# A gated cross-attention block: another opening, ternary weights made from transposed tiles, and another order of work in the last batch

## The diff under test

In the opening, the loads of x and of the two biases are issued from ScalarE's queue, nine throw-away products run on TensorE before the first transposes (`WARM`), UC is split in UB and UC, and the order of the list is another. ScalarE now copies the transposed weights, spreads the biases (`replicate`), rounds the context (`c_hi`) and scales tb1 and tb2. The row terms are computed later (ahead of score tile 3), straight into `r`, and GpSimd converts the last two mask tiles once they are done. W1 and W2 are transposed raw, and VectorE compares them with the thresholds as it takes them out of PSUM, in two instructions for each; ScalarE sums |W2|. The reciprocal square root begins with two dependent steps in place of three. In all batches ScalarE runs gelu within PSUM and then writes the high part itself, and VectorE only subtracts. In the last batch O0, Y0, the pieces of the second layer norm and F1, F2 and Y1 stand at other places. The loops over the batches are written out on every engine.

```diff
-PRO = ["WqT", "WkT", "M", "UC", "X0", "X1", "C0", "C1", "Q0", "C2", "Q1", "C3", "C4", "C5", "C6",
-       "C7", "S1", "WvT", "Wvo", "bvo"]
-
-PRO_SCORES = {"C5": [0], "C7": [1, 2, 3, 4], "S1": [5], "WvT": [6, 7]}
+PRO = ["WqT", "WkT", "M", "X0", "X1", "UB", "C0", "C1", "Q0", "Q1", "C2", "C3", "UC", "C4", "C5",
+       "C6", "C7", "WvT", "Wvo", "S1", "bvo"]
+
+PRO_SCORES = {"C3": [0], "C5": [1], "C7": [2, 3, 4], "WvT": [5], "Wvo": [6], "S1": [7]}
+
+WARM = 9
...
-LAST_TAIL = ["H0", "O1", "H1", "H2", "H3", "F0", "Y1", "F1", "F2", "F3", "H4", "H5", "H6", "H7",
+LAST_TAIL = ["H0", "O1", "H1", "H2", "H3", "F0", "F1", "F2", "Y1", "F3", "H4", "H5", "H6", "H7",
              "F4", "F5", "F6", "F7"]
-
-FIRST_SCORE = {12: ["A0"], 13: ["A1"]}
-FIRST_KEY = [{1: ["A2", "A3"], 8: ["S2"]},
-             {3: ["B0"], 5: ["B1", "B2", "B3", "O0"]}]
+LAST_KEY = {2: ["O0"], 9: ["Y0"]}
+GELU_AT = 5
+
+FIRST_KEY = [{2: ["A0"], 3: ["A1"], 4: ["A2"], 6: ["A3"]},
+             {0: ["S2"], 3: ["B0"], 5: ["O0"], 6: ["B1"], 8: ["B2"], 10: ["B3"]}]
...
-LAST_LN2_TAIL = ("O1", "O1", "O1")
-
-
-
-TERN1_AT = (9, 10)
-W2_SUM_AT = (6, 7)
-TERN2_AT = (8, 9)
-TERN3_AT = (0, 1)
+LAST_LN2_TAIL = ("O1", "H1", "H2")
+
+
+
+W2_SUM_AT = 11
...
-            batch(0)
-            with sp.Fori(1, BATCH - 1) as b:
+            for b in range(BATCH):
...
-            def ternarise(half):
-
-                w, t = weight_half(half)
-                pool.wait_ge(tern_minus, half + 1)
-                nc.gpsimd.tensor_tensor(t, t, w, ALU.add).then_inc(tern_sum, 1)
-                pool.wait_ge(tern_sum, half + 1)
-                nc.gpsimd.tensor_tensor(w, w, t, ALU.subtract).then_inc(tern, 1)
-
             def batch(b):
                 at = Batch(b)
+                if at.first:
+
+                    pool.wait_ge(r_ready, 1)
+                    for t in (2, 3):
+                        pool.wait_ge(mask_loaded[t], 16)
+                        nc.gpsimd.tensor_scalar(mbias[:, t, :], mask_i[t][:], 0, MASKED,
+                                                ALU.is_equal, ALU.mult).then_inc(mask_far, 1)
                 split_context(b)
...
-            pool.wait_ge(raw_loaded, 32)
-            for piece in range(4):
-                k, n = key_tiles(piece)
-                nc.gpsimd.tensor_copy(c_hi[0:n, k, :], raw[0:n, k, :]).then_inc(c_hi_ready, 1)
...
+                elif name == "UB":
+                    pe.wait_ge(qk_bias_loaded, 32)
+                    for col in range(DC):
+                        for e in range(DC):
+                            ins = nc.tensor.matmul(ps[:, col:col + 1],
+                                                   wT[:, 1, e, col * P:(col + 1) * P],
+                                                   bqc[:, e:e + 1], start=e == 0, stop=e == DC - 1)
...
-                    pe.wait_ge(tern, i // 2 + 1)
+                    pe.wait_ge(w1_loaded, 16)
...
+                for _ in range(WARM):
+                    nc.tensor.matmul(acc[0][:, 0:P], ident[:], ones[:], start=True, stop=True)
...
+            def sum_of_w2():
+
+                act.wait_ge(w2_loaded, 16)
+                nc.scalar.activation(w2abs[:], w2raw[:], ACT.Abs,
+                                     accum_out=wsum[:, 1:2]).then_inc(wsum_ready, 1)
+
+            def replicate(i, column):
+
+                for e in range(DC):
+                    ins = nc.scalar.activation(rep[:, i, e, :], ones[:], ACT.Identity,
+                                               scale=column[:, e:e + 1])
+                ins.then_inc(rep_ready, 1)
...
+                h, g = divmod(i, 4)
                 name = f"H{i}"
+                ps = e_ps[at.bank(name)]
                 act.wait_ge(e_full, at.use(name) + 1)
-                if i >= 4:
-
-                    act.wait_ge(e_free, at.use(f"H{i - 4}") + 1)
                 for j in range(2):
-                    f = 2 * (i % 4) + j
-                    ins = nc.scalar.activation(hid[:, i % 4, j * D:(j + 1) * D],
-                                               e_ps[at.bank(name)][:, j * D:(j + 1) * D],
+                    f = 2 * g + j
+                    ins = nc.scalar.activation(ps[:, j * D:(j + 1) * D], ps[:, j * D:(j + 1) * D],
                                                ACT.Gelu, bias=b1c[:, f:f + 1])
-                ins.then_inc(e_hi, 1)
+                ins.then_inc(h_gelu, 1)
+
+                act.wait_ge(h_gelu, at.b * 8 + (i + 1))
+                nc.scalar.activation(
+                    pt_hi[:, 2 * g:2 * g + 2, 2 * h * P:2 * (h + 1) * P],
+                    ps[:].rearrange("p (f q) -> p f q", f=2), ACT.Identity).then_inc(e_hi, 1)
...
+                        if at.first and h == 0 and k == W2_SUM_AT:
+                            sum_of_w2()
+                        if at.last and h == 1 and k == GELU_AT:
+                            nc.scalar.activation(gwarm[:], ones[:, 0:1], ACT.Gelu)
...
+            load_x(act, xl, 0, xl_loaded)
+            load_column(act, bqc, bq, qk_bias_loaded)
+            load_column(act, bkc, bk, qk_bias_loaded)
             for i, name in enumerate(PRO):
+                if name in ("WqT", "WkT", "WvT"):
+                    w = ("WqT", "WkT", "WvT").index(name)
+
+                    act.wait_ge(e_full, i + 1)
+                    nc.scalar.activation(wT[:, w, :, :],
+                                         e_ps[i % EB][:].rearrange("p (e r) -> p e r", e=DC),
+                                         ACT.Identity).then_inc(e_free, 1)
...
-                    if n == 1:
-                        sum_of_w1()
+                    if n == 2:
+                        for piece in range(4):
+                            context_high(0, piece)
                     if n == NCH:
                         exps(0, 0, 0)
                         exps(0, 0, 1)
+                        sum_of_w1()
...
+            act.wait_ge(gate_ready, 1)
+            nc.scalar.activation(tb2[:], tb2[:], ACT.Identity, scale=tg[:, 1:2]).then_inc(tb_ready, 1)
+            act.wait_ge(e_free, PRO.index("bvo") + 1)
+            nc.scalar.activation(tb1[:], tb1[:], ACT.Identity, scale=tg[:, 0:1]).then_inc(tb_ready, 1)
...
-                elif kind == "A":
-                    ins = nc.vector.tensor_copy(w1T[:, i % 2, (i // 2) * 512:(i // 2 + 1) * 512],
-                                                ps[:])
-                elif kind == "B":
-                    ins = nc.vector.tensor_copy(w2T[:, 2 * i:2 * i + 2, :],
-                                                ps[:].rearrange("p (f d) -> p f d", f=2))
+                    nc.vector.tensor_scalar(thr[:, 0:1], wmean[:], 0.5, None, ALU.mult)
+                    ins = nc.vector.tensor_scalar(thr[:, 1:2], wmean[:], -0.5, None, ALU.mult)
+                elif kind in "AB":
+
+                    if name == "A0":
+                        dve.wait_ge(e_free, PRO.index("S1") + 1)
+                    elif name == "B0":
+                        dve.wait_ge(r_ready, 2)
+                        dve.wait_ge(e_free, Batch(0).use("S2") + 1)
+                    else:
+                        dve.wait_ge(e_free, Batch(0).use(f"{kind}{i - 1}") + 1)
+                    below = junk[:].rearrange("p a d -> p (a d)")
+                    link(nc.vector.tensor_scalar(below, ps[:], thr[:, 1:2], None, ALU.is_lt))
+                    dst = (w1T[:, i % 2, (i // 2) * 512:(i // 2 + 1) * 512] if kind == "A" else
+                           w2T[:, 2 * i:2 * i + 2, :].rearrange("p f d -> p (f d)"))
+                    ins = nc.vector.scalar_tensor_tensor(out=dst, in0=ps[:], scalar=thr[:, 0:1],
+                                                         in1=below, op0=ALU.is_gt,
+                                                         op1=ALU.subtract)
...
-                link(nc.vector.tensor_scalar(var[:], mv[:, :, 1], EPS, None, ALU.add))
-                nc.vector.tensor_scalar(scaled[:, 0, :], var[:], NEWTON_W, None, ALU.mult)
-                nc.vector.tensor_scalar(scaled[:, 1, :], var[:], HALLEY_W, None, ALU.mult)
-                link(nc.vector.tensor_scalar(rt[:].bitcast(I32), var[:].bitcast(I32), 1, None,
-                                             ALU.logical_shift_right))
-                link(nc.vector.tensor_scalar(rs[:].bitcast(I32), rt[:].bitcast(I32), -1.0,
-                                             float(RSQRT_SEED), ALU.mult, ALU.add))
+                nc.vector.tensor_scalar(scaled[:, 1, :], mv[:, :, 1], EPS, HALLEY_W, ALU.add, ALU.mult)
+                link(nc.vector.tensor_scalar(scaled[:, 0, :], mv[:, :, 1], EPS, NEWTON_W, ALU.add,
+                                             ALU.mult))
+                link(nc.vector.tensor_scalar(rs[:].bitcast(I32), scaled[:, 0, :].bitcast(I32), -0.5,
+                                             RSQRT_SEED, ALU.mult, ALU.add))
...
-                                                         r_next[:, t:t + 1])
-                    if t % 2:
+                                                         r[:, b % 2, t:t + 1])
```

(70 more changed lines are left out.)

193 lines of the change are left out of this document (67 added, 126 removed).

## The computation

```python
q = layernorm(x) @ Wq + bq;  k = ctx @ Wk + bk;  v = ctx @ Wv + bv      # (4,512,256), (4,1601,256)
s = where(mask == 0, -1e9, q @ k.T / sqrt(16))                           # mask (512,1601), int32
x = x + tanh(g_x) * (softmax(s) @ v @ Wo + bo)
T = lambda W: clip(round(W / max(mean(abs(W)), 1e-8)), -1, 1)
h = gelu(layernorm(x) @ T(W1).T + b1)                                    # W1 (1024,256), exact gelu
x = x + tanh(g_f) * (h @ T(W2).T + b2)                                   # W2 (256,1024)
```

## Where the time went without the edit

| | before |
|---|---|
| median of 3 runs (lowest to highest) | 325.95 us (325.32 to 326.78) |
| the profiled execution: its time, its span | 324.02 us, 322.2 us |
| TensorE busy (PE) | 294.2 us, 91% of the span |
| VectorE busy (DVE) | 255.5 us, 79% |
| ScalarE busy (ACT) | 144.0 us, 45% |
| GpSimd busy (POOL) | 79.8 us, 25% |
| chain that ended last, by engine | PE 72%, DVE 18%, issue 6% |
| TensorE clock granted, mean | 0.979 of full |

### One profiled run, no edit

The page is one execution under the profiler, slowest core; times in us unless marked ns, Lnnn a source line. Parts: engine busy times, 40 slices in busy tenths (PEclk is TensorE's granted clock), DMA queues, the critical chain, the costliest instruction groups (busy, mean ns, idle before and its releaser), DMA issues.

```text
span 322.2 us, 6227 instructions
## 1 busy us (share of the span) xinstructions
PE 294.2 (91%) x2126; PEld 283.0 (88%) x2126; DVE 255.5 (79%) x802; ACT 144.0 (45%) x281; POOL 79.8 (25%) x70
## 2 busy tenths in 40 slices
PE   3947969989699999999999999999999999999785
PEld 2736859889599999999999999999999999998775
DVE  2899899999988887897686977977768878536774
ACT  1334252544111729763316377644227396612531
POOL 1490054106261021910010206600010229001020
PEclk9987997999889999999999999999999999999999
DMA  6996060030000001460000015500000002000010
GB/s 194 360 314 235 0 202 4 4 129 2 0 2 0 2 34 34 136 201 1 2 0 3 1 35 163 180 24 0 0 0 0 34 33 67 0 2 1 0 35 33
DMA packets 18350, 19.83 MB, mean 62 GB/s; under 512 B 2708, under 2 KB 17560, under 8 KB 18328
## 3 DMA queue, kind: packets, MB, share of 16 engines
q1 hardware_dynamic: 18328, 19.55, 18.8%
HBM read 17.45 MB, written 2.10 MB: 61 GB/s over the span
## 4 chain that ended last, share of the span: by engine, by line
PE 72%; DVE 18%; issue 6%; ACT 1%; DMA 1%; DVEq 0%; SPq 0%
PE acc L650 19%; PE s_ps L482 18%; PE e_ps L482 14%; PE e_ps L477 11%; PE acc L676 9%; DVE pt_lo L878 2%; DVE cT_lo L878 1%; DVE junk L993 1%; DVE xT_lo L878 1%; PE e_ps L581 1%; DVE tmp L1048 1%; DMA wraw<-in_L_xattn_Wk_dram 1%; DVE qT_lo L873 1%; DVE pt_lo L1103 1%; DVE mbias L1026 1%
## 5 line engine op out<-in xcount | busy, mean ns | idle before, releaser
L650 PE MATMUL acc<-pt_hi,c_hi 128*128 128x256 f32 (+1 forms) x208 | 62.3, 300 | 0.0
L650 PE MATMUL acc<-pt_hi,c_lo 128*128 128x256 f32 (+1 forms) x208 | 58.7, 282 | 0.0
L650 PE MATMUL acc<-pt_lo,c_hi 128*128 128x256 f32 (+1 forms) x208 | 58.7, 282 | 0.0
L482 PE MATMUL s_ps<-cT_hi,qT_hi 128*128 128x400 f32 (+1 forms) x128 | 48.7, 381 | 6.3 <-DVE cmax L928 3.7
L743 ACT ACTIVATE pt_hi<-e_ps 128x512 fp32r<-128x512 f32 (+1 forms) x64 | 31.6, 512 | 35.9 <-PE e_ps L477 35.7
L453 POOL TENSOR_TENSOR xr<-xr,tb 128x256 f32<-128x256 f32 x16 | 13.7, 874 | 130.5 <-DVE xn L984 130.5
L878 DVE TENSOR_TENSOR pt_lo<-e_ps,pt_hi 128x512 fp32r<-128x512 f32 (+1 forms) x64 | 36.7, 585 | 11.3 <-ACT pt_hi L743 9.5
L482 PE MATMUL s_ps<-cT_lo,qT_hi 128*128 128x400 f32 (+1 forms) x128 | 45.4, 355 | 0.0
L482 PE MATMUL s_ps<-cT_hi,qT_lo 128*128 128x400 f32 (+1 forms) x128 | 45.3, 354 | 0.0
L427 POOL TENSOR_TENSOR c_lo<-raw,c_hi 128x1024 fp32r<-128x1024 f32 (+1 forms) x16 | 31.5, 2000 | 37.4 <-ACT c_hi L765 37.4
L928 DVE CUSTOM_DVE_ANT_0 probs<-s_ps,mbias 128x402 f32<-128x402 f32 (+1 forms) x64 | 36.4, 570 | 4.7 <-issue 4.7
(11 more groups left out here) (129 smaller groups left out, 652.6 us busy)
## 6 DMA issues: line engine op xcount, KB each, us to landing
raw<-in_ctx_dram SPq DMA_DIRECT2D x4, 1536.0 KB
mask_i<-in_mask_SxS_ik_dram SPq DMA_DIRECT2D x4, 800.5 KB, 8.6
xl<-in_x_dram SPq DMA_DIRECT2D x4, 512.0 KB, 4.1
xr<-in_x_dram SPq DMA_DIRECT2D x4, 512.0 KB, 4.1
out_dram<-xr SPq DMA_DIRECT2D x8, 256.0 KB, 2.1
w1raw<-in_L_ffn_W_dram SPq DMA_DIRECT2D x1, 1024.0 KB, 9.0
w2raw<-in_L_ffn_W_dram SPq DMA_DIRECT2D x1, 1024.0 KB, 5.0
raw<-in_ctx_dram SPq DMA_DIRECT2D x4, 65.0 KB
```

The costliest lines, as they stand in the source:

```text
L482: ins = nc.tensor.matmul(ps, l, r, start=start and i == 0, stop=stop and i == len(parts) - 1)
L650: ins = nc.tensor.matmul(acc[h][:, d * D:(d + 1) * D], l, r, start=k == 0 and d == 0 and i == 0, stop=k == KT - 1 and d == DC - 1 and i == ...
```

## Timing with the edit

Run time went down by 2.7%.

| | before | changed |
|---|---|---|
| median of 5 runs (lowest to highest) | 325.32 us (323.61 to 326.78) | 316.92 us (314.07 to 318.0) |
| ratio to before, 95% interval | | 0.9732 (0.9685 to 0.978) |
| the profiled execution: its time, its span | 324.02 us, 322.2 us | 314.07 us, 312.3 us |
| TensorE busy | 294.2 us | 292.6 us |
| VectorE busy | 255.5 us | 216.2 us |

The kernel is faster by 8.4 us, 2.7%. One thing is needed to read the spans: the profiled execution of the changed kernel is the fastest of its five and the only one at full clock. The other four had mean granted clocks of 0.992, 0.989, 0.984 and 0.981, with spans of 313.8, 315.1, 315.8 and 316.2 us. So the two profiles lie 9.9 us apart and the medians 8.4.

What follows compares the result with a forecast made beforehand. VectorE, not TensorE, was taken to bound the kernel from about 20 to 90 us. The terms -12 - 1.5 - 2.5 + 3.5 gave about -12.5 us, hence 313 us, with a range of 307 to 318.5 us.

Steps and rivals of the forecast that it cites:

- The size of the opening: Before 90 us: TensorE wins back 12 us of idle time and 1 to 2 us for products at the lower clock.
- 12 of TensorE's idle time: Before 90 us: 3.1 + 2.7 and 6.0 us in three stretches, about 8 elsewhere, of which the first load keeps 4.5.
- 1.5 of clock: Before 90 us: 1 to 2 us won for TensorE's products that ran at the lower clock, 1.5 in the sum.
- ScalarE as the danger: Every tail and before the first probabilities: TensorE waits for ScalarE, 5 us a batch, about 329 us; chance of slower 0.03.
- The amount of VectorE's work: Before 90 us: VectorE loses about 25 us as row terms shorten and copies, replications, masks, W2 sum, bias scaling move.
- The gelu: Each of four batches: ScalarE takes 1.45 us per H, the last F starts about 0.9 us later, 3 to 4 lost.
- The last tail: Last batch: TensorE idles 2.9 us waiting for a layer norm in one piece; spreading it gives back 2 to 3.

## Looking back

### Why the prediction was right in its direction and too large

The prediction was 313 us from about 326, a gain of 12.5 us, within 307 to 318.5; measured were 316.92 us and a gain of 8.4 us (ratio 0.9732, interval 0.9685 to 0.978). Between the two profiled executions the gain was 9.9 us, 2.6 less than said: the opening gave 2.4 less, gelu cost 0.8 more, and 0.6 more came from elsewhere (0.2 in the last tail, 0.4 between batches 1 and 2). That the sum came so near is in part luck, as two of its terms were wrong by several us in opposite directions.

**The main cause of the gain: VectorE no longer stands behind GpSimd in the opening.** Before, GpSimd rounded and split the first context from 12.6 to 24 us, and VectorE's first row term, 0.5 us of work, took from 17.18 to 23.39 us beside it; TensorE waited 6.0 us for what came behind, and its granted clock fell to 0.66 from 20 to 30 us. From the trace of the kernel before (VectorE, GpSimd, and TensorE's wait):

```profile
17.18 6.21 DVE L993 CUSTOM_DVE_ANT_0 junk<-xl,U,uc 128x256 bf16<-128x256 f32 x1
16.05 7.92 POOL L427 TENSOR_TENSOR c_lo<-raw,c_hi 128x1024 fp32r<-128x1024 f32 x4
PE e_ps L477 <- DVE qT_lo L873: 6.0, 1, 6.0
```

Two more groups were stretched in the same way, the scaling of the bias rows (4.2 us in place of 0.7) and two row terms of the next batch. What shows the cause: the kernel before with the ternary part changed and GpSimd held until the opening's last use was over took 316.83 us, ratio 0.9755 (0.9693 to 0.9817, where the whole change has 0.9732), with all copies, masks, sums and scalings still on VectorE. In its profile the first final sum of batch 0 began 10.3 us earlier than before (107.9 in place of 118.2), of which 6.5 us are TensorE's idle time and 3.8 its busy time, at a granted clock that did not fall. What shows that it has to be taken away whole: with GpSimd held only until the row terms were done the kernel took 325.17 us, nothing won, because the second mask tile then took 6.91 us in place of 0.99; and with the ternary part changed alone it took 323.66 us (ratio 0.9979), since the first row term still took 7.3 us. GpSimd held to the end of the opening without the ternary change was not run, so what the ternary part adds beside it is open. The Trainium skill, "SBUF — State Buffer", section "Who interferes with whom", says that GpSimd and VectorE share one pair of ports to SBUF as an exclusive lock, which VectorE needs for an instruction with two SBUF inputs (against a GpSimd instruction that reads SBUF) and for `tensor_scalar` and copies in their two-port modes, and not for one with at most one SBUF input outside those modes. The traces agree: the row term (two inputs in SBUF), the mask tile and the bias scaling stalled, while beside the same GpSimd work the subtractions from PSUM stayed at 0.68 us and the layer norm's statistics at 0.42.

**The size of the opening: 13.5 us said (12 of TensorE's idle time, 1.5 of clock), 11.1 measured up to VectorE's first final sum of batch 0 (107.1 us in place of 118.2), in an execution at full clock.** Both terms were mis-sized, and the errors partly cancel. TensorE's idle time to that point fell from 20.3 to 13.0 us, 7.3 and not 12; and 4.2 us of the new busy time are the nine throw-away products, which run while the first load is under way, so that only 3.1 us were won for work that counts. That work took 8.0 us less (97.9 became 89.9), where 1.5 were said. What the clock was worth is seen in the kernel with GpSimd held, which has the products of before: 97.9 us became 94.1, 3.8 us less, when the mean clock to that point went from 0.94 to 1.00. Another 2.4 us are the first eight transposes and the eight products of M, which ran faster behind the throw-away ones; the other 1.8 us are not divided further.

The prediction gave TensorE nearly all of its idle time back and looked for no new wait. There were two: 3.7 us for ScalarE's copy of the transposed Wv, which stood behind the exponentials and the sum of |W1|, and 2.2 us at the first output product, behind VectorE's comparisons of W2 and a layer norm. With that one copy back on VectorE the wait fell to 0.4 us and the changed kernel took 313.51 us, ratio 0.9688: 1.4 us less than the changed kernel by the ratios, 2.3 to 2.8 at the same recorded clock, with intervals that overlap. The prediction had named ScalarE as the danger, but in every tail and before the first probabilities, and not at this place in its list. The wait of 2.2 us was not tested by a run.

**The clock from one execution to the next.** The profiled execution had 0.979 before and 1.0 after, but the other four executions of the changed kernel had 0.981 to 0.992 and took 1.5 to 3.9 us longer. That is why the two profiles differ by 9.9 us and the medians only by 8.4. Where in those four it fell was not recorded. In the profiles of three variants of the changed kernel, at 0.992 to 0.995, it was in one slice between 31 and 47 us. In the two of them that have the changed kernel's opening the stretch from 30 to 40 us, in which the wait for the transposed Wv ends, had 0.83, and the first sum over the keys began at 52.0 and 52.1 us in place of 50.6.

**The amount of VectorE's work.** The prediction had VectorE lose about 25 us before 90 us. The number is right at the same point of the work: up to the first final sum of batch 0 VectorE was busy for 104.6 us before and for 79.3 after. But it put together two things of unlike worth. By groups, stalls were 14.6 us of it (row terms 13.0 to 3.6, bias scaling 4.2 to 0.7, the copies of the row terms 2.0 to 0.3), and moved or saved work the rest. The kernel with GpSimd held shed 15.1 us in all (89.4) and was as fast. So the first was worth the gain, the second was not needed for it, and to move it made the 3.7 us wait.

**The gelu: 0.9 us a batch said, 1.0, 0.9, 1.0 and 1.4 measured.** The mechanism held: ScalarE needs 1.33 us for each H (1.45 were said), TensorE makes four H in 3.83 us, and the last F waits. These are what the time from the first to the last final sum of a batch grew by; with gelu written to SBUF and rounded by VectorE as before it was 7.8 to 8.0 us again in place of 8.8 to 9.4. But to undo it is not worth all of that: the kernel took 314.1 us, about 2 us less at the same recorded clock and not to be told apart by the ratios (0.9711 against 0.9732), since VectorE's rounding costs 1.2 us at the last layer norm.

**The last tail: 2 to 3 us said, for spreading the layer norm; 2.7 measured, for another reason.** The prediction took the 2.9 us for which TensorE is idle from 300 to 310 us before for a wait on the layer norm. TensorE's waits of that stretch in the kernel before were:

```profile
PE e_ps L477 <- DVE xn L984: 1.7, 1, 1.7
PE acc L676 <- DVE pt_lo L1116: 1.1, 2, 0.7
```

So 1.7 us were the layer norm and 1.1 VectorE's low parts of H. With the old order of the last batch the changed kernel took 316.77 us, which its executions cannot tell from 316.92. By the marks in the profiles the order is worth 1.0 us of the 2.7 and gives 0.6 back in the last half. Of the rest, 1.2 us are VectorE's rounding of H, which came back with the old gelu path, and 0.3 us the shorter start of the layer norm (0.74 us became 0.48); 0.2 us stay open. The step that failed is the one that ascribed it all to the order.

### What to carry to other kernels

An instruction of VectorE that takes many times its usual time is not work to be moved but a stall to be placed: look at what GpSimd does from its start to its end, and move GpSimd's block to where VectorE reads PSUM. Moving it a little only changes the victim, so look for every SBUF instruction in the new stretch first. When work goes to an engine that was 45% busy, read what stands ahead of it in that engine's list: here a 0.6 us copy behind 3.8 us of other work was a 3.7 us wait. TensorE's gain has two terms to be read apart: less idle time, and products that take less time because the clock was higher.

### What the runs showed of the hardware that was not expected

- With GpSimd held for the row terms only, VectorE's second mask tile waited not for one GpSimd instruction but for all that followed without a gap: it began at 24.92 us within the first split (2.4 us each), and got its 0.99 us only at about 30.84 us, just ahead of GpSimd's last and smallest split.
- The conversion of a mask tile, 0.99 us on VectorE, takes 5.6 us on GpSimd (11.22 us for two). No wait of another engine for it is in the trace.
- The granted clock of a stretch did not tell all of TensorE's speed at the start. With 1.00 in the first ten microseconds in both profiles, the eight products of M took 3.8 us (651 ns each) before and 2.0 us (392 ns each) with the nine throw-away products ahead of them, and the eight transposes 424 against 313 ns. The last of M ended at 10.1 us in place of 11.0, although the transposes ahead of it began 1.5 us later, when their load was there. What the throw-away products are worth in the whole time was not measured by itself.
